# A quantised two-layer network at the end of a fused kernel: time-major input, bias by TensorE, keep-busy products placed anew

**Profiler page.** How to read it: one execution, slowest core, us unless ns; L and a number is a source line. 1 busy time by engine, 2 the same in 40 slices (tenths; PEclk the granted TensorE clock), 3 DMA queues, 4 the chain that set the end, 5 groups by cost and what they waited for, 6 DMA issues and landing times.

```text
span 362.6 us, 14164 instructions
## 1 busy us (share of the span) xinstructions
PE 307.2 (85%) x5242; PEld 261.1 (72%) x5242; DVE 288.3 (79%) x994; ACT 200.1 (55%) x694; POOL 196.9 (54%) x295
## 2 busy tenths in 40 slices
PE   2898779989989998998999899989989971588993
PEld 1787628888879887887888798878879761587322
DVE  6578894788997898889889878998999880486466
ACT  5475443556655666665666556656656661253442
POOL 5013553576666766776676666667667750350013
PEclk9999999999998999999999989999999997599667
DMA  6992000000000000000000000000000000000001
GB/s 189 420 407 107 2 3 1 2 2 5 2 5 2 0 0 0 0 0 0 0 0 0 0 0 0 0 0 0 0 0 0 3 3 1 0 2 2 0 0 60
DMA packets 3219, 11.02 MB, mean 30 GB/s; under 512 B 364, under 2 KB 1268, under 8 KB 2936
## 3 DMA queue, kind: packets, MB, share of 16 engines
q1 hardware_dynamic: 3192, 10.66, 7.7%
HBM read 10.13 MB, written 0.52 MB: 29 GB/s over the span
## 4 chain that ended last, share of the span: by engine, by line
POOL 36%; issue 32%; PE 17%; DVE 10%; ACT 2%; POOLq 1%; DMA 1%; SPq 0%; DVEq 0%; ACTq 0%
POOL silu L1264 18%; POOL hidden_lo L1255 15%; POOL gated L1287 3%; DVE parts L894 2%; PE p_n L603 2%; PE p_rz L480 2%; PE p_gu L524 2%; PE p_ym L587 1%; DVE p_n L884 1%; PE p_rz L487 1%; DVE ffn_q L1220 1%; DVE addends L888 1%; DMA gru_f<-gru 1%; PE p_rz L595 1%; ACT factors L726 1%
## 5 line engine op out<-in xcount | busy, mean ns | idle before, releaser
L524 PE MATMUL p_gu<-o_hi,gu_hi 128*128 (+1 forms) x512 | 98.8, 228 | 15.0 <-DVE hidden L945 14.8
L524 PE MATMUL p_gu<-o_hi,gu_lo 128*128 (+1 forms) x512 | 98.4, 228 | 0.0
L524 PE MATMUL p_gu<-o_lo,gu_hi 128*128 (+1 forms) x512 | 98.3, 228 | 0.0
L1264 POOL TENSOR_TENSOR silu<-gate_c,sig 128x512 f32<-128x512 f32 x63 | 80.6, 1280 | 17.9 <-ACT gate_c L775 8.6
L1287 POOL TENSOR_TENSOR gated<-state,gain 128x8 f32<-128x8 f32 x128 | 26.1, 204 | 106.9 <-DVE state L898 106.9
L524 PEld LDWEIGHTS p_gu<-o_hi,gu_hi 128*128 128x128 f16 x512 | 52.9, 103 | 19.4 <-DVE hidden L945 16.1
L480 PE MATMUL p_rz<-parts,gru_hi 128*128 128x8 f16 x512 | 46.8, 171 | 23.3 <-DVE parts L894 22.7
L480 PEld LDWEIGHTS p_rz<-parts,gru_hi 128*128 128x128 f16 x512 | 36.0, 98 | 39.5 <-DVE parts L894 33.2
L1255 POOL TENSOR_TENSOR hidden_lo<-hidden,hidden_hi 128x512 f16<-128x512 f32 x55 | 63.7, 1158 | 0.0
L726 ACT ACTIVATE factors<-p_rz 128x32 f32<-128x32 f32 (+1 forms) x133 | 28.3, 212 | 58.0 <-PE p_rz L487 55.8
L888 DVE TENSOR_TENSOR addends<-z_gate,state 128x16 f32<-128x16 f32 (+1 forms) x133 | 58.0, 436 | 0.0
(11 more groups left out here) (221 smaller groups left out, 908.9 us busy)
## 6 DMA issues: line engine op xcount, KB each, us to landing
gu_f<-gate_up SPq DMA_DIRECT2D x8, 512.0 KB, 14.1
down_f<-down SPq DMA_DIRECT2D x1, 2048.0 KB, 16.3
c_w<-cond_w SPq DMA_DIRECT2D x1, 1024.0 KB, 7.6
gru_f<-gru SPq DMA_DIRECT2D x2, 384.0 KB, 4.5
ffn_sb<-ffn SPq DMA_DIRECT2D x1, 576.0 KB, 10.2
x_tok<-x_tok SPq DMA_DIRECT2D x1, 512.0 KB, 19.4
out<-down_f SPq DMA_DIRECT2D x4, 128.0 KB, 2.0
xT_sb<-xT SPq DMA_DIRECT2D x1, 448.0 KB, 5.0
```

Of the source, the lines that this page charges most:

```text
L524: last = pe.matmul(bank_[:, f * D:(f + 1) * D], (gu_hi, gu_lo, gu_hi)[product][:, e, w], (x_hi, x_hi, x_lo)[product], start=product == 0, ...
L1264: pool.tensor_tensor(silu[:, e % 2, :], gate_c[:, e % 2, :], sig[:, e % 2, :], ALU.mult)\
```

**Starting point.**

| What | Value |
|---|---|
| median of 3 runs | 363.6 us (362.53 to 365.3) |
| span of the profiled execution | 362.6 us |
| TensorE busy / VectorE busy | 307.2 us / 288.3 us |
| mean granted TensorE clock | 0.947 |
| gelu of one whole tile (128x1024), of a half tile, ScalarE L858 | 1.21 us, 0.78 us |
| maximum of six gelu tiles, VectorE L1210 | 5.0 us |
| keep-busy products from 328 us on, L603 | 23 |
| last VectorE operation of the output starts | 359.64 us |

**Task.**

```python
def _quant_per_tensor(x):
    scale = jnp.maximum(jnp.max(jnp.abs(x)), MIN_RANGE) / QP
    return (_ste_round(x / scale), scale)

def _qlinear(x2d, w, b):
    xq, sx = _quant_per_tensor(x2d)
    wq, sw = _quant_per_tensor(w)
    out = jnp.matmul(xq, wq.T) + b[None, :]
    return out * (sw * sx)
...
h = _qlinear(x.reshape(-1, D), w1, b1)          # 1024 tokens, 128 -> 512
h = jax.nn.gelu(h, approximate=False)
o = _qlinear(h, w2, b2)                         # 512 -> 128
...
x = x + _L1_ffn_ref(_L1_cond_ref(x, cond_1024, ...), w1, b1, w2, b2)
```

**Modification.** Rounded y is written time-major (y_round is a strided view, y_flat the same memory read in order), so that the products of the first layer read y_q without a stride. GpSimd's two operations for b2 go; instead TensorE writes b2 into the PSUM banks of the second layer by a product with a row of ones, in float32, and the second layer adds to it; the last VectorE operation then adds x1_tok. Eight keep-busy products ahead of the second maximum become two after each of three gelu tiles, with b2's products between them; seven behind it become four, and four behind the first maximum become three.

```diff
-BUSY_Y_IN, BUSY_Y_BEHIND = 2, 4
-BUSY_H_BEFORE, BUSY_H_IN, BUSY_H_BEHIND = 8, 2, 7
+BUSY_Y_IN, BUSY_Y_BEHIND = 2, 3
+BUSY_GELU, BUSY_H_IN, BUSY_H_BEHIND = 2, 2, 4
...
-        y_round = down_f[:, 4:6, :, :].rearrange("p e f d -> p (e f) d")
-        y_q = sb("y_q", [D, B, T], BF16)
+        y_round = down_f[:, 4:6, :, :].rearrange("p e f d -> p (e f d)").rearrange("p (t b) -> p b t", b=B)
+        y_q = sb("y_q", [D, N], BF16)
+        y_flat = down_f[:, 4:6, :, :].rearrange("p e f d -> p (e f d)")
...
-            y_by_time = y_q[:, :, :].rearrange("p b t -> p t b")
             for f in range(FB):
                 for h in range(2):
                     if f == 0:
                         pe.wait_ge(y_q_ready, h + 1)
-                    last = pe.matmul(ffn1_banks[f][:, h, :].rearrange("p (t b) -> p t b", b=B),
-                                     w_q[:, 0, f * D:(f + 1) * D], y_by_time[:, h * T // 2:(h + 1) * T // 2, :],
-                                     start=True, stop=True)
+                    last = pe.matmul(ffn1_banks[f][:, h, :], w_q[:, 0, f * D:(f + 1) * D],
+                                     y_q[:, h * F:(h + 1) * F], start=True, stop=True)
                     last.then_inc(ffn1_ready, 1)
-            pe.wait_ge(gelu_ready, len(HALVES) + 1)
-            keep_busy(BUSY_H_BEFORE, p_n[:, 1, :])
-            all_max(1, BUSY_H_IN, p_n[:, 1, :])
-            keep_busy(BUSY_H_BEHIND, p_n[:, 1, :])
+            def bias2(q):
+
+                pe.matmul(ffn2_banks[q][:, 0:2 * D].rearrange("p (c d) -> p c d", c=2), ones_f[:, :],
+                          ffn_b2[0:1, :].rearrange("p (a d) -> p a d", a=1).to_broadcast([1, 2, D]),
+                          start=True, stop=False)
+
+            pe.wait_ge(gelu_ready, 3)
+            bias2(2)
+            bias2(3)
+            keep_busy(BUSY_GELU, p_gu[:, 1, :])
+            for k in (4, 5):
+                pe.wait_ge(gelu_ready, k)
+                keep_busy(BUSY_GELU, p_gu[:, 1, :])
+            bias2(0)
+            pe.wait_ge(gelu_ready, 6)
+            bias2(1)
+            all_max(1, BUSY_H_IN, p_gu[:, 1, :])
+            keep_busy(BUSY_H_BEHIND, p_gu[:, 1, :])
...
-                                         w_q[:, 1, f * D:(f + 1) * D], start=f == 0, stop=f == FB - 1)
+                                         w_q[:, 1, f * D:(f + 1) * D], start=False,
+                                         stop=f == FB - 1 and k == 1)
...
-                dve.tensor_scalar(y_q[:, :, times], y_round[:, :, times], -ROUND, None, ALU.add)\
-                    .then_inc(y_q_ready, 1)
+                half = slice(h * F, (h + 1) * F)
+                dve.tensor_scalar(y_q[:, half], y_flat[:, half], -ROUND, None, ALU.add).then_inc(y_q_ready, 1)
...
-            dve.wait_ge(x1_b2_ready, 1)
+            dve.wait_ge(x1_kept, CHUNKS)
...
-                                         scalar=out_step[:, 1:2], in1=x1_b2[:, at, :],
+                                         scalar=out_step[:, 1:2], in1=x1_tok[:, at, :],
...
-            pool.wait_ge(step_ready, 4)
-            pool.tensor_scalar(b2_step[:, :], ffn_b2, out_step[:, 1:2], None, ALU.mult).then_inc(b2_ready, 1)
-            pool.wait_ge(b2_ready, 1)
-            pool.wait_ge(x1_kept, CHUNKS)
-            pool.tensor_tensor(x1_b2[:, :, :], x1_tok[:, :, :],
-                               b2_step[:, :].rearrange("p (a d) -> p a d", a=1).to_broadcast([D, CHUNKS, D]),
-                               ALU.add).then_inc(x1_b2_ready, 1)
```

More of the change, by code:

```diff
@@ L291, in build @@
         gelu_bias = sb("gelu_bias", [D, FB])
-        b2_step = sb("b2_step", [D, D])
-        x1_b2 = down_f[:, 2:4, :, :].rearrange("p e f d -> p (e f) d")
         o_sb = down_f[:, 0:2, :, :].rearrange("p e f d -> p (e f) d")
@@ L392, in build @@
         q_ready_dve = sem("q_ready_dve")
-        b2_ready = sem("b2_ready")
-        x1_b2_ready = sem("x1_b2_ready")
         ffn2_ready = sem("ffn2_ready")
```

**Predicted.** The prediction took the tail after 337 us as one dependent sequence, with TensorE on the chain twice. 3.2 + 2.0 less about 1.0 for the clock made 4.2 us, giving 359.4 us, range 357.4 to 361.8.

**Outcome.** The kernel now needs 1.0% less time.

The changed kernel takes 360.47 us (358.25 to 364.69, 4 runs), the kernel before 363.87 us in the same comparison: ratio 0.9899, 95% interval 0.985 to 0.9948, so faster by 0.5 to 1.5%. Measured again beside an experiment, the ratio was 0.9925 (0.9882 to 0.9969). The ratios and intervals leave slow executions out and the medians don't, so a ratio can differ from the quotient of its medians.

The account below looks back on a forecast made before the run.

Parts of the forecast that it names:

- 3.2 us up to the second maximum: Tail to the last maximum: 2 us earlier, near 347.2, plus a 1.2 us wait behind keep-busy work gone.
- 2.0 us from GpSimd: GpSimd's 2.66 us addition of b2 goes; VectorE's conversion beside it, 2.71 us against 0.74 before, returns 2 us.
- 1.0 us given back by a lower clock at the last products: Last products, at mean clock 0.73: fewer keep-busy products before them; about 1.0 us lost, 1.5 if 0.50 throughout.
- The two causes: In the tail: strided first-layer input costs TensorE a factor of two; GpSimd's b2 addition slows a VectorE conversion.
- the first gelu start 0.45 us earlier: After the first-layer products: gelu about 0.45 us earlier, then tiles at ScalarE's and VectorE's pace, about 1.2 us each.
- That the stride halves the rate: First-layer products at clock 0.50: a pair takes 0.86 us with time-major input instead of 1.70.
- an empty queue in front of the transpose: TensorE at the second maximum: if its queue is empty, the 1.2 us wait behind keep-busy work goes.
- The other side of the forecast: Clock stays 0.50, b2 and keep-busy products queue 6 us before the transpose: 362.5 us; within 1% 0.39, slower 0.04.
- The price of one b2 product: b2 products on TensorE, four-pass float32 of 256 columns: estimated 0.85 us each at half clock.

**Why the prediction came out as it did.**

The forecast was 359.4 us (357.4 to 361.8), a gain of 4.2 us made of three terms: 3.2 us up to the second maximum, 2.0 us from GpSimd, and 1.0 us given back by a lower clock at the last products. The measured ratio, 0.9899, is a gain of about 3.7 us of 363.87 us; measured a second time it was 0.9925, about 2.7 us. The two causes were named rightly. One term was too large by 0.5 us, one had the wrong sign and was off by 1.5 us, and a cost of 0.7 us was missed; that these errors nearly cancel in the traced tail, 4.60 us where the sum was 4.2, is luck.

**The main cause.** From the third block of the first layer to the second maximum VectorE and ScalarE no longer wait for TensorE, since the first layer's products read their input without a stride and are done in half the time; and VectorE no longer waits for GpSimd. With the time-major input alone the kernel took 360.46 us (ratio 0.9907, 0.9873 to 0.9941), and its tail, counted from the last copy of x1T to the end, shrank from 28.24 to 25.47 us. With GpSimd's two operations on b2 alone removed it took 361.32 us (0.9939, 0.9911 to 0.9967), with a tail of 26.12 us. The two add up to 4.89 us; both together with the rest of the change gave 4.60 us.

The tail of the two traces in four steps, each counted from the start of the x1T copy (334.36 us before, 332.86 us after):

| Step | Before, us | After, us | Gain so far |
|---|---|---|---|
| second rounding starts | 18.05 | 15.35 | 2.70 |
| conversion of the third quarter starts | 22.93 | 18.14 | 4.79 |
| last output ready | 25.76 | 20.47 | 5.29 |
| end of the span | 28.24 | 23.64 | 4.60 |

**Up to the second maximum: forecast 3.2 us, measured 2.70.** The forecast let the first gelu start 0.45 us earlier; in the trace of the table it starts 0.16 us later (7.00 instead of 6.84 us after the copy), in a second trace of the changed kernel 0.30 us earlier (6.54 us). The step that failed counted the time-major layout as free for whoever writes it. ScalarE and VectorE now write y_round with a step of 32 bytes, and one such write takes 0.68 us on VectorE instead of 0.48 and 0.71 instead of 0.47 on ScalarE, with two of them in a row on the chain. The 0.46 us between the two traces are not the change's: in the first the clock was down at the two keep-busy products inside the first maximum, so that they took 0.85 us, where they take 0.43 us in the kernel before and in the second trace. In the second trace the second rounding starts 15.14 us after the copy, a gain of 2.91 us.

**That the stride halves the rate was right.** At a granted clock of 0.50 a pair takes 0.87 us where it took 1.70. The Trainium skill, page "SBUF — State Buffer", section "Door 1: The DMA port swizzle", says that accesses to one 16-byte line run at full rate and that each crossing to a new line costs; a step of 128 two-byte elements crosses at every element, and the trace agrees with 1.70 against 0.87 us.

**The new keep-busy order brings no gain here, and the kernel with it measured slower.** The forecast counted 1.2 us for an empty queue in front of the transpose. That came: the transpose is 2.34 us earlier after the copy, 1.13 us of it because the maximum's last stage is earlier and 1.21 us because nothing holds it back. But the time-major input brings this by itself: with it alone, and the old eight products kept, those are over 1.6 us ahead of the maximum's last stage. Alone, in the kernel before, the new order shortens the tail by 0.73 us (ratio 0.9977, 0.9942 to 1.0011). With the old keep-busy products put back into the changed kernel the tail was 22.53 us, shorter than with the change, and the kernel took 357.33 us (0.9812, 0.978 to 0.9844); the changed kernel, measured beside it, had 0.9925 (0.9882 to 0.9969). The intervals don't meet: with the new order the kernel was slower by about 1.1%, some 4 us, on four executions of the one and ten of the other. The traced tails account for 0.8 to 1.1 us of that, most of it at the stores. The rest isn't explained, and that the order causes it isn't shown: it may lie ahead of the tail, as the copy of x1T starts anywhere from 331.83 to 335.31 us over the ten traces.

**GpSimd: forecast 2.0 us, measured 2.1.** Between the first two steps of the table the gain grows by 2.09 us, and with the two operations alone removed the same conversion took 0.69 us instead of 2.71. In the kernel before, the conversion ends 0.55 us after GpSimd's addition does (357.37 and 356.82 us), as if it had run only then. The Trainium skill, "SBUF — State Buffer", section "SBUF: two separate sides", gives a reason: VectorE in a two-port mode and GpSimd share one port pair as an exclusive lock, so that the later one waits for the whole instruction. The trace agrees with 2.71 against 0.69 us. That this conversion runs in such a mode is inferred: it goes over 1024 elements a partition in 0.69 us, where VectorE's maximum over as many takes 1.22 us.

**The clock at the last products: forecast a loss of 1.0 us, measured a gain of 0.50.** The step reasoned that fewer keep-busy products leave a lower clock. But VectorE no longer stands still for 2 us, and TensorE's wait between the second layer's first and second quarter fell from 2.81 to 0.77 us; the clock stays at 1.00. The products of the last two quarters take 1.07 us instead of 1.58. The number of keep-busy products alone does not decide it: with GpSimd's two operations alone removed and all the old keep-busy products kept, these products took 1.07 us too; with the time-major input alone, where the 2.81 us wait stays, they took 1.91 us.

**A cost that wasn't seen: the stores, 0.69 us.** The four store issues on SyncE take 2.63 us from first to last, against 2.41 us before. Before, they waited for the last output; now the outputs come faster than the issues, the second of which takes 1.26 us, and the span ends 3.17 us after the last output instead of 2.48 (3.11 us in the second trace of the change).

**The other side of the forecast was real, but not for this kernel.** It let the clock stay at 0.50, so that b2's products queue ahead of the transpose, and gave 362.5 us. With the first layer's stride put back and all the rest of the change kept, that happens: a pair of b2's products takes 2.00 us instead of 1.13, the transpose comes 4.7 us behind the maximum's last stage, and the kernel takes 364.66 us, ratio 1.0028 to the kernel before (1.0002 to 1.0055). b2 on TensorE and the new keep-busy places, taken together, need the time-major input. The price of one b2 product, estimated at 0.85 us at half clock, was 1.00 us.

**What to carry to other kernels.**

Look at what a matmul's moving operand strides over before adding work around it: here dense reads halved the products and took TensorE off the chain. For a long elementwise operation on GpSimd, look at what VectorE runs beside it: here an addition of 2.66 us held a conversion on VectorE up by 2 us. When a stage gets faster, look at what issues the results next; here four store issues took back 0.69 of 5.29 us. Measure the parts of a change one by one: here the kernel was fastest (ratio 0.9812 against 0.9925) with one of the parts left out.

**What the runs showed of the hardware that was not expected.**

- The granted clock was 0.50 from 338.0 to 350.5 us in the kernel before and from 337 to 350 us with GpSimd's operations removed, TensorE busy without a gap all that time, most of it on strided products. In the two other kernels with strided products it was 0.50 through the first layer too. With time-major products it rose before, within or just behind the first layer in all six traces. Why it stays down there isn't shown.
- When it rises is worth little here: with four, three or two keep-busy products behind the first maximum it rose before, within or behind the first layer, with tails of 23.30, 23.37 and 23.64, and 23.40 us.
- A step of 32 bytes in what VectorE and ScalarE write costs 40 to 50% (0.68 against 0.48 us on VectorE, 0.71 against 0.47 us on ScalarE).
- One store issue on SyncE took 1.26 us in the changed kernel among others of 0.35 to 0.44 us, and 0.83 to 1.26 us in eight of ten traces; in the kernel with the old keep-busy products put back, and in the one with only the new keep-busy order, none was over 0.45 us. What makes it long wasn't found.
